# Weights of v centred by matrix products, the first Toeplitz matrix loaded directly, and a reordered ramp

### What does this kernel compute?

```python
# x, ctx: (16, 256, 512); 32 heads of 8 rows; everything in float32
x = x + tanh(g_xattn) * xattn(ctx, ctx, layernorm(x))     # per head: all products k_i*v_j, causal
#   convolution of length 512 with that head's 512 taps, + D * product, times q, summed over i
x = x + tanh(g_ffn) * ffn(layernorm(x))
# ffn: x = silu(x_prev * conv_w[:, 0] + x * conv_w[:, 1])
#   q, k, v, g = silu(x @ Wq), x @ Wk, x @ Wv, x @ Wg     # 16 heads; rotary on q and k
#   logits = einsum('bhld,hdr->bhlr', v, router_w)        # two routes; argmax, softmax, running counts
#   o = tril(q_exp @ k_exp^T) @ v ; o = (o - mean) / sqrt(var + eps)   # over the 32 columns of a head
#   out = (silu(g) * o) @ Wout
```

### Which lines change?

Wv is passed transposed. With a matrix that subtracts the mean of each group of 32, 16 fp32 products of TensorE make the centred Wv in four PSUM banks, and 16 narrow ones make the router's columns; both are rounded and split from PSUM. The router weights are loaded by columns, not broadcast. Head 0's Toeplitz matrix is loaded directly from the kernel's taps, which are passed with 128 zeros in front; D is added along its anti-diagonal, and it is split in place. The remainders of head 0's third and fourth product move from GpSimd to the vector engine. tanh(g_ffn) is applied at the output addition, not to Wout. Wq and Wk are split in step -1, Wg and Wout in step 0. The order of loads and of the statistics in steps -2 and -1 is new. The setup buffers and the work buffers are laid out in another order (not shown).

```diff
...
-            eng.dma_start(taps[0:NH, P:P + L], ssm_kernel).then_inc(s_taps_in, 16)
+            eng.dma_start(kx[:, 0, :, :], ctx_t[0]).then_inc(s_kx[0], 16)
+            eng.dma_start(x_in[:, 0, :], xg[0]).then_inc(s_x[0], 16)
+            first = ssm_kernel[0, :]
+            eng.dma_start(toep_raw, bass.AP(tensor=first.tensor, offset=first.offset + 1, ap=[[1, P], [1, L]])
+                          ).then_inc(s_raw, 16)
+            eng.dma_start(anti, consts[:, C_ANTI:C_ANTI + P]).then_inc(s_raw, 16)
+            eng.dma_start(d_first, ssm_D[0:1].rearrange("(a n) -> a n", a=1).partition_broadcast(P)).then_inc(s_raw, 16)
+            eng.dma_start(x_in[:, 1, :], xg[1]).then_inc(s_x[1], 16)
+            eng.dma_start(taps[0:NH, :], ssm_kernel).then_inc(s_taps_in, 16)
             eng.dma_start(d_tap[0:NH, :], ssm_D.rearrange("(h a) -> h a", a=1)).then_inc(s_taps_in, 16)
-            eng.dma_start(kx[:, 0, :, :], ctx_t[0]).then_inc(s_kx[0], 16)
-            eng.dma_start(const[:, :], consts).then_inc(s_consts, 16)
-            eng.dma_start(x_in[:, 0, :], xg[0]).then_inc(s_x[0], 16)
             eng.dma_start(kx[:, 1, :, :], ctx_t[1]).then_inc(s_kx[1], 16)
...
+                    if h >= -1:
+                        toeplitz(p, h + 2)
...
+            def prepare_logit_weights():
+                eng.wait_ge(s_wv, 16)
+                eng.wait_ge(router_step, 2)
+                n = P // HDV
+                for c in range(CH):
+                    for d in range(CH):
+                        ins = nc.tensor.matmul(bank[7][:, c * RH + d * n:c * RH + (d + 1) * n], wv_t[:, d, c * P:(c + 1) * P],
+                                               router_h[:, d, :], start=True, stop=True)
+                ins.then_inc(logit_w_ps, 1)
+            def prepare_value_weights():
+                for c in range(CH):
+                    for d in range(CH):
+                        ins = nc.tensor.matmul(bank[V_BANKS[c]][:, d * P:(d + 1) * P], wv_t[:, d, c * P:(c + 1) * P],
+                                               prep[:, 0:P], start=True, stop=True)
+                    ins.then_inc(v_w_ps, 1)
...
                     if can_wait(h):
                         eng.wait_ge(keT_sb, h)
+                    else:
+                        eng.wait_ge(logit_low, 1)
                     transpose4(bank[7], lambda c: z[:, c * P:(c + 1) * P], zT_ps)
...
-                    eng.wait_ge(s_toep[1 - p], 16 * (t + p + 1))
+                    if h == -1:
+                        eng.wait_ge(toep_first, 1)
+                    else:
+                        eng.wait_ge(s_toep[1 - p], 16 * ((h + 2) // 2))
+                    if h == 0:
+                        eng.wait_ge(qx_ready, 2)
...
-                    if isinstance(h, int) and h == 0:
-                        eng.wait_ge(w_ready, CH)
+                    if h == 0:
+                        eng.wait_ge(qk_low, 1)
+                        eng.wait_ge(v_low, CH)
...
-                if pre:
+                if pre and h != -1:
...
-                if front:
-                    if pre:
+                if h == -1:
+                    prepare_logit_weights()
+                if front:
+                    if pre and h != -1:
                         eng.wait_ge(qx_ready, h + 3)
                     add_transposed(h + 1)
+                if h == -1:
+                    eng.wait_ge(qn_ready, h + 3)
+                    transpose4(bank[0], lambda c: qn[:, c * P:(c + 1) * P], qT_ps)
+                    prepare_value_weights()
...
+                    if h == 0:
+                        eng.wait_ge(g_low, 1)
                     project(bank[5], yT_p, w_all_p, G0, DV, g_ps, y_low, h + 1)
...
+            eng.dma_start(const[:, :], consts[:, 0:C_COLS]).then_inc(s_consts, 16)
+            eng.dma_start(prep[:, :], consts[:, C_CENTRE:C_END]).then_inc(s_prep, 16)
+            eng.dma_start(router[:, :, :], router_w.rearrange("h v r -> (h v) r").rearrange("(c p) r -> p c r", p=P)
+                          ).then_inc(s_prep, 16)
+            def round_weights(c0, cols, src, loaded, n, done):
+                eng.wait_ge(loaded, 16 * n)
+                eng.activation(w_all_p[0][:, :, c0:c0 + cols], src[:, :, :], ACT.Copy).then_inc(done, 1)
+            def round_logit_weights():
+                eng.wait_ge(logit_w_ps, 1)
+                eng.activation(w_all_p[0][:, :, LOG0:V0], bank[7][:, 0:CH * RH].rearrange("p (c n) -> p c n", c=CH), ACT.Copy
+                               ).then_inc(logit_high, 1)
+            def round_value_weights(c):
+                eng.wait_ge(v_w_ps, c + 1)
...
                 eng.wait_ge(s_wout, 16)
-                eng.wait_ge(gates_ready, 1)
-                eng.activation(w_out[:, :, :], w_out[:, :, :], ACT.Copy, scale=gates[:, 1:2]).then_inc(wout_ready, 1)
-                eng.wait_ge(wout_ready, 1)
-                eng.activation(w_out_p[0][:, :, :], w_out[:, :, :], ACT.Copy).then_inc(w_high, 1)
...
                 if pre:
                     kv_round(p, 0, h + 2)
+                if first_step:
+                    eng.dma_start(wv_t[:, :, :], Wv_t.rearrange("(c p) n -> p c n", p=P)).then_inc(s_wv, 16)
+                    eng.wait_ge(raw_d, 1)
+                    eng.activation(toep[:, 0, 0, :], toep_raw, ACT.Copy).then_inc(toep_high, 1)
...
                     kv_round(p, 1, h + 2)
                 if first_step:
-                    eng.wait_ge(s_gates, 48)
...
+                    eng.activation(taps_p[0:NH, 0, :], taps[0:NH, :], ACT.Copy).then_inc(taps_high, 1)
+                    eng.dma_start(w_qk[:, :, 0:DK], Wq.rearrange("(c p) n -> p c n", p=P)).then_inc(s_wqk, 16)
+                    eng.dma_start(w_qk[:, :, DK:2 * DK], Wk.rearrange("(c p) n -> p c n", p=P)).then_inc(s_wqk, 16)
...
-                if first_step:
-                    for w, c0, cols in ((Wq, 0, DK), (Wk, K0, DK), (Wg, G0, DV)):
-                        eng.dma_start(w_all[:, :, c0:c0 + cols], w.rearrange("(c p) n -> p c n", p=P)
-                                      ).then_inc(s_weights, 16)
-                    eng.dma_start(w_out[:, :, :], Wout.rearrange("(c p) n -> p c n", p=P)).then_inc(s_wout, 16)
-                if setup_step:
-                    weights_high(3)
+                if h == 0:
+                    round_weights(G0, DV, w_g, s_wg, 1, g_high)
                 if back:
...
+                    if first_step:
+                        eng.dma_start(gates[:, 0:1], g_xattn.rearrange("(a n) -> a n", a=1).partition_broadcast(P)
+                                      ).then_inc(s_gates, 16)
+                        eng.dma_start(gates[:, 1:2], g_ffn.rearrange("(a n) -> a n", a=1).partition_broadcast(P)
+                                      ).then_inc(s_gates, 16)
+                    if h == -1:
+                        eng.wait_ge(s_gates, 48)
+                        eng.activation(gates[:, :], gates[:, :], ACT.Tanh).then_inc(gates_ready, 1)
+                        round_logit_weights()
+                        round_weights(0, 2 * DK, w_qk, s_wqk, 2, qk_high)
+                        kv_round(p, 2, h + 2)
+                        kv_round(p, 3, h + 2)
                     eng.wait_ge(qT_ps, h + 3)
                     if can_wait(h + 1):
                         eng.wait_ge(mul_last, h + 1)
                         eng.wait_ge(mul_done[CH - 1], h + 1)
-                    extend(qx[:, p, :, :], bank[2], qx_ready)
+                    extend(qx[:, p, :, :], bank[0 if h == -1 else 2], qx_ready)
+                    if first_step:
+                        eng.dma_start(w_conv[:, :, :], conv_w.rearrange("(c p) k -> p c k", p=P)).then_inc(s_gates, 16)
+                        eng.dma_start(w_g[:, :, :], Wg.rearrange("(c p) n -> p c n", p=P)).then_inc(s_wg, 16)
+                        eng.dma_start(w_out[:, :, :], Wout.rearrange("(c p) n -> p c n", p=P)).then_inc(s_wout, 16)
...
+                if h == 0:
+                    output_weights_high()
...
-                if pre:
...
+                if h == -1:
+                    for c in range(CH):
+                        round_value_weights(c)
...
-            eng.wait_ge(s_consts, 16)
...
+                    rsqrt(rstd1, ve1, 1, ve1_ready, h + 3, rstd1_ready)
                 if pre:
                     products(t, p, 0, h + 2)
                     products(t, p, 1, h + 2)
+                if h == -2:
+                    rsqrt(rstd1, ve1, 1, ve1_ready, h + 3, rstd1_ready)
+                if pre:
                     kv_rest(p, 0, h + 2)
                     kv_rest(p, 1, h + 2)
...
-                if pre:
+                if pre and h >= 0:
                     rsqrt(rstd1, ve1, 1, ve1_ready, h + 3, rstd1_ready)
                 if back:
                     eng.wait_ge(qk_copied, h + 1)
                     if can_wait(h):
                         eng.wait_ge(qke_ready, h)
+                    else:
...
-                    kv_rest(p, 2, h + 2)
-                    kv_rest(p, 3, h + 2)
```

(155 more changed lines are left out.)

86 lines of the change are left out of this document (16 added, 70 removed).

### Where does the old version spend its time?

How to read it: one execution, slowest core, us unless ns; L and a number is a source line. 1 busy time by engine, 2 the same in 40 slices (tenths; PEclk the granted TensorE clock), 3 DMA queues, 4 the chain that set the end, 5 groups by cost and what they waited for, 6 DMA issues and landing times.

```text
span 921.9 us, 17871 instructions
## 1 busy us (share of the span) xinstructions
PE 856.9 (93%) x6528; PEld 724.3 (79%) x6528; DVE 720.5 (78%) x1528; ACT 435.7 (47%) x938; POOL 730.2 (79%) x613
## 2 busy tenths in 40 slices
PE   0578999999999999999999999999999999999973
PEld 0467888888888888888888888888888888888852
DVE  4867787987778889877787897778878877788742
ACT  2454544545545444554544545545445455454330
POOL 6568898788889888888899888888988888887331
PEclk9889999999999999999999999999999999999996
DMA  8211211222221122222211222222112222210000
GB/s 284 60 53 52 59 26 44 64 63 65 64 64 43 25 61 64 64 64 65 62 34 35 61 64 64 65 63 61 26 42 64 64 64 63 64 46 12 2 12 23
DMA packets 25990, 52.44 MB, mean 57 GB/s; under 512 B 2544, under 2 KB 3696, under 8 KB 25904
## 3 DMA queue, kind: packets, MB, share of 16 engines
q1 hardware_dynamic: 22304, 46.59, 18.7%
q10 hardware_dynamic: 3600, 4.72, 1.6%
HBM read 42.75 MB, written 8.55 MB: 56 GB/s over the span
## 4 chain that ended last, share of the span: by engine, by line
PE 86%; DVE 5%; issue 4%; DMA 1%; ACT 1%; POOL 1%; POOLq 0%; ACTq 0%; DVEq 0%
PE bank L319 37%; PE bank L290 23%; PE bank L268 9%; PE bank L277 6%; PE bank L352 4%; PE bank L337 4%; PE bank L303 2%; DMA w_all<-in_L_ffn_Wv 1%; PE bank L306 1%; DVE z_terms L756 1%; DVE w_all L719 0%; PE bank L402 0%; DVE z_terms L743 0%; DVE w_all_low L725 0%; POOLq L66 0%
## 5 line engine op out<-in xcount | busy, mean ns | idle before, releaser
L290 PE MATMUL bank<-kv_pair,toep 128*128 128x512 f32 x960 | 247.9, 405 | 11.4 <-DVE z_terms L747 6.6
L643 POOL TENSOR_TENSOR kv_pair<-kv,kv_pair 128x576 fp32r<-128x576 f32 x128 | 182.3, 1436 | 54.9 <-ACT kv_pair L487 54.9
L290 PEld LDWEIGHTS bank<-kv_pair,toep 128*128 128x128 f32 x960 | 177.2, 192 | 53.1 <-DVE z_terms L747 12.6
L634 POOL TENSOR_TENSOR kv<-kx 128x512 f32<-128x512 f32 x128 | 174.4, 1363 | 6.7 <-DMA const<-shape_consts 6.7
L649 POOL TENSOR_TENSOR o_rstd<-o_ve,minus_half 128x16 f32<-128x16 f32 x32 | 93.1, 2909 | 82.6 <-DVE o_ve L815 82.6
L487 ACT ACTIVATE kv_pair<-kv 128x576 fp32r<-128x576 f32 x128 | 87.9, 688 | 108.2 <-POOL kv L637 108.2
L319 PE MATMUL bank<-w_all_high,yT_high 128*128 128x512 f32 (+2 forms) x512 | 120.2, 356 | 2.8 <-DVE gated L856 2.8
L756 DVE TENSOR_TENSOR z_terms<-z_terms 128x512 f32<-128x512 f32 (+1 forms) x96 | 117.4, 1249 | 0.0
L319 PE MATMUL bank<-w_all_low,yT_high 128*128 128x512 f32 (+2 forms) x512 | 111.8, 340 | 0.0
L319 PE MATMUL bank<-w_all_high,yT_low 128*128 128x512 f32 (+2 forms) x512 | 106.1, 339 | 0.0
L913 DVE TENSOR_TENSOR out_sb<-bank,x 128x512 f32<-128x512 f32 x32 | 22.1, 691 | 105.6 <-PE bank L319 105.6
(11 more groups left out here) (102 smaller groups left out, 1588.7 us busy)
## 6 DMA issues: line engine op xcount, KB each, us to landing
toep<-taps_dram SPq DMA_DIRECT2D x32, 512.0 KB, 7.1
kx<-in_ctx SPq DMA_DIRECT2D x32, 384.0 KB, 7.4
x_in<-in_x SPq DMA_DIRECT2D x32, 256.0 KB
out_x<-out_sb SPq DMA_DIRECT2D x32, 256.0 KB
w_all<-in_L_ffn_Wv ACTq DMA_DIRECT2D x1, 1024.0 KB, 11.9
w_all<-in_L_ffn_Wg ACTq DMA_DIRECT2D x1, 1024.0 KB, 9.9
w_out<-in_L_ffn_Wout ACTq DMA_DIRECT2D x1, 1024.0 KB, 16.2
router<-in_L_ffn_router_w ACTq DMA_DIRECT2D x1, 512.0 KB, 7.3
```

The source lines that it names most:

```text
L290: ins = nc.tensor.matmul(bank[lc % 2][:, :], toep[:, 1 - p, a, (lc - mc) * P:(lc - mc + 1) * P], kv_p[b][:, 1 - p, mc, 0:FULL], start=(mc ...
L634: eng.tensor_tensor(view(kv[:, c % 2, 0:FULL], [[ROW, NROT], [1, ROW]]), view(kx[:, p, c, 0:ROW], [[0, NROT], [1, ROW]]), view(kx[:, p, c, ...
L643: eng.tensor_tensor(kv_p[1][:, p, c, :], kv[:, c % 2, :], kv_p[0][:, p, c, :].bitcast(F32), ALU.subtract).then_inc(kv_ready[c], 1)
```

### How long did it take before?

| | before |
|---|---|
| median of 3 runs | 923.17 us |
| the profiled execution | 923.74 us, span 921.9 us |
| TensorE busy | 856.9 us, 93% |
| VectorE busy | 720.5 us, 78% |
| GpSimd busy | 730.2 us, 79% |
| ScalarE busy | 435.7 us, 47% |
| TensorE busy, 0 to 15 us | 0.00 us |
| TensorE busy, 15 to 30 us | 4.91 us |
| TensorE busy, 30 to 45 us | 9.50 us |
| TensorE busy, 45 to 60 us | 9.70 us |
| TensorE busy, 60 to 75 us | 11.78 us |
| TensorE busy, 75 to 90 us | 14.03 us |
| TensorE busy, 600 to 750 us | 149.47 us |

### What was expected?

The prediction took the vector engine's weight preparation to bound the ramp before step 0. Step 0 opening 17 us earlier, less 3 and 1 us given back, made 13 us: 910 us, range 904 to 916.

### Faster or slower?

The kernel now needs 1.5% less time.

The changed kernel takes 909.85 us (median of 4 runs, 909.07 to 911.48) against 923.63 us before (median of 4): the ratio is 0.9853, with a 95% interval of 0.9832 to 0.9874. The profiled execution took 909.48 us with a span of 907.7 us, against 921.9 us.

The account below looks back on a forecast made before the run.

Parts of the forecast that it names:

- Only the ramp matters; the steady loop stays.: In the steady state TensorE has no idle time to win and the loop is unchanged; only the ramp ahead counts.
- The vector engine's chain bounds the ramp before; the earlier convolution is not the gain.: Ramp between 21.86 and 51.34 us: vector engine centres Wv and makes router columns until 27.7 us; products with q wait.
- The convolution starts at 11 to 12 us.: Ramp: head 0's first convolution, needing two products, one remainder and the directly loaded taps, starts at 11 to 12 us.
- 18 us from there to x2.: Ramp, from convolution start to x2: matmuls, last part, transposes, router products and waits for two remainders take 18 us.
- The 30 wide convolution products had been priced at 405 ns each, 12.2 us.: Head 0 in the ramp: 30 matmuls at 405 ns are 12.2 us, a term of the 18 us to x2.
- The router's products, a guess of 1.5 us: Head 0 in the ramp: router products take 1.5 us, a term of the 18 us to x2.
- 4.5 us more to z.: Ramp, from x2 to z: 4.5 us, so step 0 opens at about 34.5 us in place of 51.34.
- Some 4 us are given back in step 0: Step 0: about 3 us lost as value-weight splitting holds the third convolution chunk, perhaps 1 us by splitting Wg and Wout.
- The value products, a guess of some 5 us: Before step 0: the 16 value products take some 5 us of TensorE, lying partly in the wait for z.
- The sum.: Whole kernel: 17 us won before step 0, less 3 and 1 given back, is 13 us; 910 us predicted.
- The other outcome that I had named: Steps -1 and 0: late weight loads or their rounding and splitting stall over 17 us; kernel takes 927 us; slower 0.03.

### Why was the prediction right, and where its terms were off?

The forecast was 910 us (904 to 916) and the measured time 909.85, a ratio of 0.9853 to the kernel before. **The main cause of the gain is that the weights of v and the router's columns are no longer prepared by the vector engine in the ramp.** With that work put back on the vector engine, and the direct load and the new order kept, the kernel took 928.24 us, a ratio of 1.0035. Head 0's first product with q moved from 15.92 back to 29.02 us (31.05 before), and the transposes of z, the normalised input of the feed-forward part, that open step 0 from 37.00 back to 50.65 us (51.34 before): of the 14.3 us won there, 13.6 hang on that work.

- *Only the ramp matters; the steady loop stays.* Right. From the attention scores of step 0 to the end it is 842.0 us before and 842.1 after, and between 600 and 750 us TensorE was busy 149.47 us in both.
- *The vector engine's chain bounds the ramp before; the earlier convolution is not the gain.* Right. The direct load alone, put into the kernel before behind x, let the convolution start at 18.17 us instead of 21.86 and left the time unchanged (925.59 us, ratio 1.0). With the vector engine free, the direct load is worth some 2 to 3 us: with the first matrix taken through DRAM again the changed kernel took 914.11 us, ratio 0.9888, an interval that overlaps the changed kernel's a little, and its scores came 2.4 us later.
- *The convolution starts at 11 to 12 us.* Too early; it was 14.26. The matrix was split by 11.85 us (the split began at 11.17 and took 0.68). But TensorE works in its program's order, and the transposes of q's rows stand ahead of the convolution. They waited until 13.5 us for the scalar engine, which had two roundings of products, the matrix and the taps in its queue first.
- *18 us from there to x2.* Right in total: 14.26 to 31.97 us is 17.7. But two terms in it were off by 2 us, one each way. The 30 wide convolution products had been priced at 405 ns each, 12.2 us. That is the length of one from start to end, and they overlap: in the kernel before 960 of them were busy 247.9 us, 258 ns each. In the changed kernel head 0's took 9.2 us of busy time, and the whole convolution with its narrow products 10.2 (14.26 to 24.43). The router's products, a guess of 1.5 us that no row gave, took 3.63. That the two cancel is luck.
- *4.5 us more to z.* It was 5.0, of which 2.52 us is GpSimd's root of one column, slowed by the vector engine's split beside it (2.01 in the kernel before, beside a shorter split). So step 0 opened at 37.00 and not at 34.5, and 14.3 us were won by then and not 17.
- *Some 4 us are given back in step 0: 3 by the third chunk of the convolution, which waits while the value weights are rounded and split, and 1 by the splits of Wg and Wout.* This step failed. From the transposes of z to the scores it took 28.53 us before and 28.63 after: 0.1 us. The chunk did wait, but 1.32 us, and up to the first projection of step 0 the changed kernel took 7.25 us from z where the kernel before took 7.71, as convolution products there ran at a granted clock of 0.50 from 51 to 55 us: 18 of them in 6.11 us, against twice 9 in 2.33 after. From there to the scores 0.6 us was lost (20.82 and 21.38). Only what the change adds had been priced: the kernel before had a scaling and a rounding of Wout one after the other on the scalar engine (2.01 and 1.92 us) and a split of Wout (3.11 us on the vector engine) in that stretch. The value products, a guess of some 5 us, took 3.74 and lay almost wholly in the wait for z, of which 1.43 us was left. The clock was 1.00 behind them, but whether they brought that isn't shown: it rose at 31.8 us, as the first of them began.
- *The sum.* 17 - 4 = 13 us was forecast and 14.3 - 0.1 = 14.2 us measured in the spans. The total was right partly by luck: the gain up to step 0 was put 2.7 us too high and the loss behind it 3.9 us too high.

Lines of the kernel before on which the account of step 0 rests (start us, us, operation):

```profile
52.11 6.11 PE L290 MATMUL bank<-kv_pair,toep 128*128 128x512 f32 x18
...
61.57 1.92 ACT L470 ACTIVATE w_out_high<-w_out 128x2048 fp32r<-128x2048 f32 x1
...
64.43 3.11 DVE L730 TENSOR_TENSOR w_out_low<-w_out,w_out_high 128x2048 fp32r<-128x2048 f32 x1
```

The other outcome that I had named, late loads of the weights stalling steps -1 and 0, did not occur: no wait of TensorE up to 95 us ended on a weight load. The new order needs the rest of the change, though: with the weights on the vector engine the kernel was slower than the old one by 0.35% (0.21 to 0.49). In its trace z came 0.7 us sooner than in the kernel before, but step 0's first product with q followed the transposes of z by 6.0 us instead of 2.4, as the splits stood together ahead of it.

### What carries over to other kernels?

When two chains run side by side in a ramp, find which of them ends last at the join before pricing either: here one part alone was worth 0, and some 2 to 3 us once the other was gone. The mean length of one operation is not its cost where operations overlap; take busy time over count. Price the loss of moved work against what stood in that place before, not against an empty place. One-time preparation that can be written as a product by a small constant matrix belongs on TensorE while it idles: it leaves the busy vector engine, and its results lie in PSUM, from where the vector engine's splits were short here (2.48 us for four, against 5.54 from SBUF).

### What did the runs show of the hardware that I had not expected?

- *An operation of GpSimd on a single column can take as long as the vector engine's work beside it.* The same root took 0.55 to 0.57 us alone and 2.52 us beside a 2.28 us subtraction of two SBUF operands; with that subtraction held back it took 0.55 us. The Trainium skill, "SBUF — State Buffer", section "Who interferes with whom", says that a VectorE instruction with two SBUF inputs contends with a GpSimd instruction that reads SBUF, as its second input comes through a read interface that both share. The trace agrees with that: the root ended 0.4 us behind the subtraction. Where the vector engine's subtraction began 0.07 us behind one GpSimd subtraction and ahead of the next, the first of GpSimd's kept its 1.41 us, the vector engine's took 3.49 in place of 2.28 and GpSimd's second 3.48, as if the one that began later had waited each time.
- *The same subtraction is cheap from PSUM.* Four splits of 128x512 took 2.48 us with one operand in PSUM and 5.54 us with both in SBUF, both times beside GpSimd's products, which took 1.24 us beside the first and 1.65 to 1.67 beside the second.
- *Three small loads ahead of another can cost more than they bring.* With 320 KB of direct loads issued before them, the constants were issued 2.1 us later and took 8.9 us from issue to landing where they had taken 5.3. GpSimd, which waits for them, began 5.8 us later (13.29 and 7.54), and the kernel took 0.68% more.
